# A new order of steps on each engine in the attention and rows parts of a fused two-layer kernel

### What does this kernel compute?

```python
x = x + pvt_block(ln_channels(x))   # 2x2 patch embedding to 16 tokens of 128, two layer norms,
                                    # q; 2x2 reduction of the keys' rows to 4 keys, layer norm, k and v;
                                    # softmax attention of 8 heads, projection, residual, then
                                    # layer norm, gelu(h @ w1 + b1) @ w2 + b2, residual
t = t + moe(ln(t))                  # softmax router over 8 experts, the best 2 weighted, 32 -> 32 each
x = x + blur5x5(ln_channels(x))
t = t + recurrence(ln(t))           # W t, batch norm over all rows, y = sigmoid(wx + y V^T), 64 steps
```

### Which lines change?

No instruction is added or taken away. The lists of steps are put in another order in both parts, and the loop bounds are shifted so that every step still runs for p = 0 to 7. Since a list is cyclic, most of the diff is another cut of the same circle; relative orders that do change are, in attention: TensorE's reduce_rows now stands ahead of turn_p, so that average follows turn_p at once; ScalarE's norm_n, square_h and square_x stand ahead of exponent, and keep_hn follows; VectorE's shift_n stands ahead of mask_values 0 and weigh_keys behind both variances; GpSimd's add_bias moves up to follow add_beta, and spread_keys follows the power of n. In the rows part, the list of TensorE mixes up, down and routing steps anew, ScalarE does gelu 0 to 2 ahead of the next norm_u, VectorE's choose_first follows total_e; among the experts' steps VectorE's and GpSimd's relative order is the same as before.

```diff
@@ -366,21 +366,21 @@
                 for dy in range(2):
                     mm = pe.matmul(bank(0)[:, 0:D], ones[:, :], w["pew"][:, dy * D:dy * D + D], start=(dy == 0), stop=(dy == 1))
                 mm.then_inc(s["pe_summed"], 1)
-                for i in range(0, PAIR + 2):
-                    on(i - 2, spread_values, 1)
-                    on(i, turn_x)
-                    on(i - 2, spread_values, 0)
-                    on(i - 2, score)
-                    on(i, embed)
-                    on(i - 1, turn_hn)
-                    on(i - 2, turn_p)
-                    on(i - 1, reduce_rows)
-                    on(i - 2, average)
-                    on(i - 1, query)
-                    on(i - 2, turn_a)
-                    on(i - 1, turn_sr)
-                    on(i - 1, keys_and_values)
-                    on(i - 2, project)
+                for i in range(-2, PAIR + 1):
+                    on(i - 1, turn_p)
+                    on(i - 1, average)
+                    on(i, query)
+                    on(i - 1, turn_a)
+                    on(i, turn_sr)
+                    on(i, keys_and_values)
+                    on(i - 1, project)
+                    on(i, spread_values, 1)
+                    on(i + 2, turn_x)
+                    on(i, spread_values, 0)
+                    on(i, score)
+                    on(i + 2, embed)
+                    on(i + 1, turn_hn)
+                    on(i + 1, reduce_rows)
 
...
@@ -488,21 +488,21 @@
                     act.activation(aT[:, :], both_banks(4), ACT.Copy).then_inc(s["aT_kept"], 1)
 
                 load_table(act, "exp")
-                for i in range(-2, PAIR + 2):
-                    on(i - 2, exponent)
-                    on(i - 1, norm_n)
-                    on(i, square_h)
-                    on(i - 1, keep_hn)
-                    on(i - 2, keep_p)
-                    on(i + 1, guess_x)
-                    on(i - 2, keep_a)
-                    on(i - 1, keep_q)
-                    on(i - 1, keep_sr)
-                    on(i - 2, keep_aT)
-                    on(i - 1, keep_keys_and_values)
-                    on(i - 1, spread_keys)
-                    on(i + 1, keep_x)
-                    on(i + 2, square_x)
+                for i in range(2, PAIR + 6):
+                    on(i - 5, keep_q)
+                    on(i - 5, keep_sr)
+                    on(i - 6, keep_aT)
+                    on(i - 5, keep_keys_and_values)
+                    on(i - 5, spread_keys)
+                    on(i - 3, keep_x)
+                    on(i - 4, norm_n)
+                    on(i - 3, square_h)
+                    on(i - 2, square_x)
+                    on(i - 5, exponent)
+                    on(i - 4, keep_hn)
+                    on(i - 2, guess_x)
+                    on(i - 5, keep_p)
+                    on(i - 5, keep_a)
 
...
@@ -560,15 +560,15 @@
                 pool.memset(half_p[:, :], -0.5).then_inc(s["half_set"], 1)
                 pool.memset(xm[:, :], 0.0).then_inc(s["zeros_set"], 1)
                 pool.wait_ge(s["half_set"], 1)
-                for i in range(-1, PAIR + 2):
-                    on(i - 1, add_beta)
-                    on(i, scale_x)
-                    on(i - 2, spread_keys)
-                    on(i - 1, power, "n", nr, nv)
-                    on(i + 1, center_x)
+                for i in range(-2, PAIR + 2):
+                    on(i + 1, scale_x)
+                    on(i - 1, power, "sr", sr, sv)
+                    on(i, add_beta)
                     on(i - 2, add_bias)
-                    on(i, power, "h", hr, hv)
-                    on(i - 1, power, "sr", sr, sv)
+                    on(i, power, "n", nr, nv)
+                    on(i - 1, spread_keys)
+                    on(i + 2, center_x)
+                    on(i + 1, power, "h", hr, hv)
 
...
@@ -731,24 +731,24 @@
                     dve.scalar_tensor_tensor(out=pew, in0=widen(pe_mean[:, :], 2, D), scalar=-1.0 / D, in1=pew,
                                              op0=ALU.mult, op1=ALU.add).then_inc(s["pe_set"], 1)
 
-                for i in range(-2, PAIR + 2):
-                    on(i - 2, weigh_keys)
-                    on(i, variance_h)
-                    on(i + 1, variance_x)
-                    on(i - 1, stats_sr)
-                    on(i, gain_h)
-                    on(i - 1, norm_sr)
-                    on(i + 1, rstd_x)
-                    if i == -1:
+                for i in range(-3, PAIR + 1):
+                    on(i - 1, add_residual)
+                    on(i, mask_values, 1)
+                    on(i + 3, sum_x)
+                    on(i + 1, shift_n)
+                    if i == -2:
                         set_embedding()
-                    on(i, stats_n)
-                    on(i - 2, add_residual)
-                    on(i - 1, mask_values, 1)
-                    on(i + 2, sum_x)
-                    on(i - 1, mask_values, 0)
-                    on(i - 1, shift_scores)
-                    on(i, shift_n)
-                    on(i, norm_n)
+                    on(i, mask_values, 0)
+                    on(i, shift_scores)
+                    on(i + 1, norm_n)
+                    on(i + 2, variance_h)
+                    on(i + 3, variance_x)
+                    on(i, weigh_keys)
+                    on(i + 3, rstd_x)
+                    on(i + 1, stats_sr)
+                    on(i + 2, gain_h)
+                    on(i + 1, norm_sr)
+                    on(i + 2, stats_n)
 
 
 CHOOSE = 11
@@ -1011,48 +1011,48 @@
                 pe.wait_ge(s["dist_clamped"], 1)
                 pe.matmul(bank(7)[:, 0:288], w["block"][:, :], w["mix"][:, :], start=True, stop=True).then_inc(s["mix_summed"], 1)
                 for i in range(-7, PAIR + 7):
-                    on(i + 5, up, 6)
-                    on(i + 5, down, 2)
-                    on(i + 5, down, 3)
-                    on(i - 5, share, 4)
-                    on(i + 5, up, 7)
-                    on(i - 5, gate, 7)
-                    on(i - 5, share, 5)
-                    on(i + 2, turn_parts)
-                    on(i + 5, down, 4)
-                    on(i - 5, share, 6)
-                    on(i + 6, turn_u, 1)
-                    on(i - 4, gate, 0)
-                    on(i + 5, down, 5)
-                    on(i - 5, share, 7)
-                    on(i - 4, gate, 1)
-                    on(i + 5, down, 6)
-                    on(i - 5, turn_m)
-                    on(i + 5, down, 7)
-                    on(i + 6, up, 0)
-                    on(i + 6, up, 1)
-                    on(i - 6, blur_rows)
-                    on(i + 6, up, 2)
-                    on(i - 4, gate, 2)
+                    on(i + 6, down, 2)
                     on(i - 7, turn_r)
                     on(i - 4, share, 0)
+                    on(i + 7, turn_u, 0)
+                    on(i + 4, turn_e)
                     on(i - 4, gate, 3)
+                    on(i - 6, turn_x2)
                     on(i - 4, share, 1)
-                    on(i - 6, turn_x2)
-                    on(i + 4, turn_e)
-                    on(i + 6, up, 3)
                     on(i - 4, gate, 4)
-                    on(i + 6, down, 0)
                     on(i - 4, share, 2)
+                    on(i + 6, down, 3)
+                    on(i - 4, gate, 5)
+                    on(i + 6, up, 5)
+                    on(i + 6, up, 6)
+                    on(i + 6, up, 7)
+                    on(i + 6, down, 4)
+                    on(i + 6, down, 5)
+                    on(i - 4, share, 3)
+                    on(i + 7, up, 0)
+                    on(i + 6, down, 6)
+                    on(i + 7, up, 1)
+                    on(i - 7, project)
+                    on(i - 4, gate, 6)
+                    on(i - 4, share, 4)
+                    on(i + 7, up, 2)
+                    on(i - 4, gate, 7)
                     on(i + 4, route)
-                    on(i - 4, share, 3)
-                    on(i + 7, turn_u, 0)
-                    on(i - 4, gate, 5)
-                    on(i + 6, up, 4)
-                    on(i + 6, up, 5)
-                    on(i - 7, project)
-                    on(i + 6, down, 1)
-                    on(i - 4, gate, 6)
+                    on(i + 6, down, 7)
+                    on(i - 4, share, 5)
+                    on(i + 7, turn_u, 1)
+                    on(i + 3, turn_parts)
+                    on(i - 4, share, 6)
+                    on(i - 3, gate, 0)
+                    on(i - 4, share, 7)
+                    on(i - 3, gate, 1)
+                    on(i + 7, down, 0)
+                    on(i - 4, turn_m)
+                    on(i + 7, up, 3)
+                    on(i + 7, down, 1)
+                    on(i - 5, blur_rows)
+                    on(i + 7, up, 4)
+                    on(i - 3, gate, 2)
 
...
@@ -1160,37 +1160,37 @@
                 act.wait_ge(s["dist_clamped"], 1)
```

(142 more changed lines are left out.)

### What did one profiled run look like?

The page is one execution under the profiler, slowest core; times in us unless marked ns, Lnnn a source line. Parts: engine busy times, 40 slices in busy tenths (PEclk is TensorE's granted clock), DMA queues, the critical chain, the costliest instruction groups (busy, mean ns, idle before and its releaser), DMA issues. The chain is left out here.

```text
span 672.2 us, 16371 instructions
## 1 busy us (share of the span) xinstructions
PE 557.1 (83%) x6417; PEld 402.5 (60%) x6417; DVE 480.5 (71%) x1221; ACT 371.1 (55%) x729; POOL 319.0 (47%) x310
## 2 busy tenths in 40 slices
PE   1478989999979539999999954878999997659997
PEld 1367878877867427778677743224555444326886
DVE  3558888998773347789988887678999997403443
ACT  2367677867845147667567422224655555543554
POOL 4446755765552036656765642345677665410000
PEclk9788999999998669999999985789999999768998
DMA  6500000000000010000000000000000000000112
GB/s 219 198 1 1 3 1 2 2 1 2 2 1 2 1 47 1 1 1 1 1 2 1 1 0 0 3 3 2 3 2 3 3 3 2 1 0 32 63 64 95
DMA packets 2813, 13.04 MB, mean 19 GB/s; under 512 B 304, under 2 KB 560, under 8 KB 2352
## 3 DMA queue, kind: packets, MB, share of 16 engines
q1 hardware_dynamic: 2736, 11.99, 4.8%
HBM read 7.80 MB, written 4.19 MB: 18 GB/s over the span
## 5 line engine op out<-in xcount | busy, mean ns | idle before, releaser
L875 PEld LDWEIGHTS banks<-pack,f_mid 128*128 128x128 f32 x512 | 62.4, 192 | 12.9 <-issue 12.7
L875 PE MATMUL banks<-pack,f_mid 128*128 128x128 f32 x512 | 63.7, 275 | 0.0
L864 PE MATMUL banks<-f_hnT,pack 128*128 128x512 f32 x128 | 62.8, 606 | 0.0
L1065 ACT ACTIVATE f_mid<-banks,pack 128x512 f32<-128x512 f32 x64 | 42.8, 688 | 30.8 <-PE banks L864 19.3
L926 PE MATMUL banks<-f_pT,select 128*128 128x512 bf16 x128 | 44.8, 409 | 11.7 <-DVE f_mid L1430 9.9
L1430 DVE TENSOR_TENSOR f_mid<-banks,XA 128x512 f32<-128x512 f32 x68 | 44.4, 684 | 9.0 <-PE banks L926 8.9
L1640 DVE TENSOR_TENSOR H<-XA,Y 128x128 f32<-128x128 f32 x64 | 23.9, 373 | 37.5 <-ACT Y L1607 37.5
L1607 ACT ACTIVATE Y<-banks,r_bias 128x64 f32<-128x64 f32 x128 | 33.4, 311 | 26.8 <-PE banks L1590 26.1
L407 ACT ACTIVATE a_xm<-banks 64x512 f32<-64x512 f32 x32 | 36.3, 1136 | 18.3 <-PE banks L238 17.7
L1590 PEld LDWEIGHTS banks<-Y,pack 128*128 128x128 f32 x256 | 33.9, 192 | 11.0 <-ACT Y L1607 10.3
L1582 PE MATMUL banks<-XN3T,r_wxsT 128*128 128x128 f32 (+1 forms) x124 | 40.2, 414 | 0.0
(11 more groups left out here) (244 smaller groups left out, 1462.5 us busy)
## 6 DMA issues: line engine op xcount, KB each, us to landing
out<-H SPq DMA_DIRECT2D x7, 512.0 KB, 2.6
XA<-in_x SPq DMA_DIRECT2D x1, 2048.0 KB, 7.2
pack<-in_pack SPq DMA_DIRECT2D x1, 1483.0 KB, 5.7
XA<-in_x SPq DMA_DIRECT2D x2, 512.0 KB, 5.3
XA<-in_x SPq DMA_DIRECT2D x1, 1024.0 KB, 4.9
pack<-in_pack SPq DMA_DIRECT2D x1, 626.0 KB, 4.8
pack<-in_pack SPq DMA_DIRECT2D x1, 579.0 KB, 3.6
f_select<-in_select SPq DMA_DIRECT2D x1, 512.0 KB, 3.5
```

The source lines that it names most:

```text
L864: pe.matmul(bank(1 + g % 3), w["w1"][:, k * P:k * P + P], half(hnT, q % 2), start=True, stop=True)\
L875: mm = pe.matmul(bank(4 + q % 2)[:, t * D:t * D + D], mid[:, at:at + P], w["w2"][:, k * D:k * D + D], start=(k == 0 and t == 0), stop=(k = ...
L1065: act.activation(mid[:, (g % 4) * W:(g % 4) * W + W], bank(1 + g % 3), ACT.Gelu, bias=w["b1"][:, k:k + 1]).then_inc(s["gelu_done"], 1)
```

### How long did it take before?

| | |
|---|---|
| median of 3 runs | 674.22 us (673.04 to 674.79) |
| the profiled execution | 673.97 us, span 672.2 us |
| busy, share of span | PE 83%, PEld 60%, DVE 71%, ACT 55%, POOL 47% |
| attention, 100 to 120 us | PE 18.70 of 20, DVE 17.89, ACT 15.45, POOL 11.62 |
| experts, 500 to 540 us | PE 38.23 of 40, DVE 37.19, ACT 24.58, POOL 25.18 |
| between MLP and experts, 380 to 420 us | PE 24.03 of 40, DVE 31.66, granted clock 0.73 |
| first gelu of the rows part starts | 254.82 us, right behind 3.18 us of norm_u on ScalarE |

### Did it help?

Slower: a run takes 2.8% more time than it did.

The new order takes 690.88 us, median of 4 runs (688.63 to 698.85), against 673.63 us, median of 4 runs of the kernel before (671.26 to 674.79). The ratio is 1.028, with a 95% interval of 1.019 to 1.037: slower by 2.8%, about 17 us. The profiled execution took 688.63 us, with a span of 686.8 us.

What follows compares the result with a forecast made beforehand. The prediction took TensorE's own loop as attention's limit and summed 674.2 + 9 - 2.5 + 1.5 - 1 = 681 us, taken as 679 us because other bubbles in attention may shrink; range 663 to 689 us.

Steps and rivals of the forecast that it cites:

- attention's +9 us: Attention: about 1.4 us more ahead of average for each pair, over 7 pairs some +9 us.
- While the MLP runs, TensorE is busy for all of 40 us, so nothing is to be gained: Rows part, MLP: TensorE is already full for all of 40 us, so the new order gains nothing there.
- TensorE's loop sets attention's period, not VectorE: Attention: TensorE's own loop is the limit, a pair taking about 23 us, with both engines about nine tenths busy.
- Average right behind turn_p costs about 1.4 us a pair, as nothing fills the time of ScalarE's copy: Attention: turn_p 0.66, keep_p 0.61 and some 0.2 us handing over now precede average, about 1.4 us more a pair.
- The wait ahead of turn_hn is freed and given back in full, as ScalarE reaches the copy keep_hn only 2.9 us behind embed's end: Attention: TensorE's 1.17 us idle ahead of turn_hn mostly goes, but is lost again ahead of reduce_rows.
- other bubbles: Attention: other idle times may shrink, so the forecast was taken as 679 us instead of the sum of 681.
- The first gelu starts about 2.5 us sooner: Rows part, MLP start: norm_u of the next pair no longer stands ahead of the first gelu, -2.5 us.
- Between MLP and experts +1.5 us: Between MLP and experts: VectorE has one choose_first more left over, about +1.5 us.
- Experts -1 us: Experts: the order is nearly the same, -1 us or so.
- The other side: VectorE sets the period and its freed time comes back, 665 us: Attention: VectorE sets the period, 0.9 us of held-up subtraction and some waits return every pair, about 665 us in all.

### Why was the prediction right in its sign and wrong in its size?

The prediction gave 679 us, slower, with a range of 663 to 689 us. The change measured 690.9 us, 17 us slower than before; more than three times the predicted 5 us, and outside the range. That the change would slow the kernel came true for a reason that the prediction did not have: its own costs lay in attention, which gave only 4.4 of the 17 us. Without that reason the kernel comes out near the forecast, at a median of 682.3 or 677.0 us with either of the two moves told next; that is partly luck, as attention's +9 us was twice what it measured.

A pair's MLP is worked in eight steps up, gelu and down, numbered 0 to 7, and add_mlp 0 follows down 3.

**The main cause of the 17 us is a circle of waits that the new order closed in the MLP part of the rows, worth about 15 us.** In ScalarE's list half_tanh (a step of the routing) was put ahead of norm_u 1, keep_xT and gelu 5; it waits for VectorE's choose_second, which was put behind add_mlp 0 of a later pair; that add waits for TensorE's down 3; and TensorE's down 5 waits for gelu 5, and leads to the next down 3. In each of four rounds ScalarE stood idle for 4.44 us and TensorE for 1.91 us; a round took 20.9 us in place of 18.0, and two of them 22.6 and 22.2 us, with about 3.4 us each at the lower clock. With half_tanh moved behind gelu 5 the stage from the last add of attention to the last add of the MLP went from 169.4 to 153.4 us; with choose_second moved ahead of the add instead, to 153.0 us; with attention left as before, that second move took the kernel from 684.6 to 669.4 us.

The steps, one by one:

- *"While the MLP runs, TensorE is busy for all of 40 us, so nothing is to be gained"*: this is the step that failed. That there was nothing to gain was true: with the circle cut, a pair takes 18.0 to 18.1 us, where the old list took 18.0. But a full engine has all the more to lose. The old order kept it full (40.00 of 40 us); in the new one it is busy for 35.28 of 40 us, as it waits for ScalarE's gelu. The prediction followed no wait through the new lists of this part, and the term of +15 us was missing from the sum.
- *TensorE's loop sets attention's period, not VectorE*: right. VectorE's held-up subtraction fell from 1.34 to 0.42 us, and the pair still became longer; and with nothing but two steps of TensorE swapped in the kernel before, a pair took 1.15 us more.
- *Average right behind turn_p costs about 1.4 us a pair, as nothing fills the time of ScalarE's copy*: right in itself. From the start of reduce_rows to that of average it was 2.97 us before (137.06 to 140.03) and 4.37 after (139.34 to 143.71). With that swap alone (reduce_rows ahead of turn_p) put into the kernel before, a pair took 24.42 us instead of 23.27.
- *The wait ahead of turn_hn is freed and given back in full, as ScalarE reaches the copy keep_hn only 2.9 us behind embed's end*: too dark. It reached it 1.8 us behind (136.65 to 138.43). From embed's start to turn_hn's the time fell by 1.34 us (5.01 to 3.67), and from turn_hn to reduce_rows it grew by only 0.99 us (1.87 to 2.86); 0.24 us more came back in the rest of the pair, about the 2 us in 7 pairs that the forecast took off its sum for other bubbles. So a pair costs 0.81 us more and not 1.4, and attention as a whole cost 4.4 us in the traces and 4.8 us by medians (1.005, 1.001 to 1.010, with attention alone new), where the sum had +9; by the ratio it is 3.6 us.
- *The first gelu starts about 2.5 us sooner*: right in size for the stage, though not for the gelu itself. From attention's last add to the MLP's first it is 25.3 us, before 27.9; the first gelu comes 15.4 us behind attention's last add, before 17.1, only 1.6 us sooner.
- *Between MLP and experts +1.5 us*: not seen. It is 28.8 us from the last add_mlp to the first weigh, before 29.0.
- *Experts -1 us*: right; 138.1 us from first to last weigh, before 138.8. The part behind them, for which the sum had no term, came out 3.7 us shorter in this trace, at a clock of 0.93 against 0.86.
- *The other side: VectorE sets the period and its freed time comes back, 665 us*: it did not happen. In attention VectorE's busy time fell from 169.1 to 166.1 us, and attention took 4.4 us longer. Over the whole kernel it fell by 23 us with the same instructions, and that shortened the MLP stage by no more than 1.2 us: with half_tanh moved, the stage took 153.4 us, with 134.8 us of VectorE's time from attention's end to the first weigh, against 154.6 us with 148.8 us before; the sooner start of the MLP is in this too.

The terms measured add up: +4.4 in attention, +14.7 up to the first weigh and -4.5 behind it give +14.6 us, by which the profiled spans differ. The medians differ by 17.3 us; the profiled run of the change was the shortest of its four, at a mean clock of 0.921, and the longest had 0.904. What decides in which runs the clock stays low for longer was not separated.

### What carries over to other kernels?

Before trusting a new order of steps, follow each moved step that waits for another engine once around: who stands behind it in its list, what needs them, and whether that leads back to what it waits for. Such a circle sets the period by its own length, even where no engine is full; its mark in a trace is the same idle time round after round, here 4.44 us on ScalarE and 1.91 us on TensorE four times running. Look also at how long each input had been there before the step that needs it: half_tanh's was 3.8 us early in the old order, and that slack is what the new order used up. A lower busy time of one engine, here 23 us less of held-up instructions on VectorE, brings time only where the wait that ends last is one of that engine's.

### What did the runs show of the hardware?

An instruction of VectorE can be held up until one of GpSimd ends. In the kernel before:

```profile
335.05 1.27 POOL L1226 TENSOR_TENSOR f_res<-H,XA 128x512 f32<-128x512 f32 x1
335.16 1.20 DVE L101 TENSOR_SCALAR f_evar<-f_evar 128x32 f32<-128x32 f32 x1
```

An instruction on 128x32 numbers that takes 0.18 us elsewhere took 1.20 us and ended at 336.36, within 0.04 us of GpSimd's end at 336.32. The Trainium skill, page "SBUF — State Buffer", section "SBUF: two separate sides", states that the port pair which the two share is an exclusive lock held for the whole instruction; by that rule the small instruction waits for GpSimd's end, and the trace agrees. Counted over the whole trace, 84 VectorE instructions of the kernel before took at least 0.15 us longer than the same instruction at its quickest, 53.6 us in all. Every one of them began while a GpSimd instruction ran and ended 0.02 to 0.29 us behind its end. All of them read two tensors in SBUF or were a tensor_scalar there; of 143 VectorE instructions that read a PSUM bank and began with at least 0.4 us of a GpSimd instruction left, none was longer. The other way round it was little: 13 GpSimd instructions, 2.7 us. In the new order 52 VectorE instructions were held up, for 26.3 us. So a mere order of steps took away half of it, and the time did not follow. (The busy time fell by 23 us and not by 27, as it counts only once where two instructions overlap.)

Runs of one and the same kernel differ by 10 us, and the mean granted clock of TensorE differs with them: with half_tanh moved, 673.2 us at a mean of 0.926 and 683.1 us at 0.907.
